# Attention scores packed causally: 384 of 512 columns in each PSUM bank, in sixteen 64x64 products

### What is the reference?

```python
q = (einsum('bsd,dhk->bshk', x, wq) + bq) / sqrt(64)
k = einsum('bsd,dhk->bshk', x, wk) + bk
logits = einsum('bqhd,bkhd->bhqk', q, k)           # 8 x 128 x 128 for one sequence
logits = where(mask, logits, -1e10)                # for 128 tokens: key <= query
weights = softmax(logits, axis=-1)
x = einsum('bhqk,bkhd->bqhd', weights, v)
```

### What does the change do?

Queries are split into a low half (rows 0 to 63) and a high half (64 to 127). A low query never needs a key above 63. So of each head only three quarters of the square are made: the high rows with all 128 keys, the low rows with 64. Two heads share a set of 128 partitions: in `slots`, the high rows of heads of pairs 0 and 1 stand on partitions 0 to 63, those of pairs 2 and 3 on 64 to 127, 128 columns each, and behind them the low rows, 64 columns each. One bank holds 2 x 128 + 2 x 64 = 384 columns. Mask, maximum, exponential and scaling work on the packed rows; the turning writes each piece to its place in the unpacked layout, whose empty quarter is zeroed once at the start. Exponentials stay eight per sequence, four of them 64 columns wide. Maxima become two instructions, inverse sums two per half.

```diff
+HQ = S // 2
+PACK = 2 * S + 2 * HQ
...
+        slots = (slice(0, S), slice(S, 2 * S), slice(2 * S, 2 * S + HQ), slice(2 * S + HQ, PACK))
...
-                    pool.tensor_tensor(probs[par][:, 0:4], probs[par][:, 0:4], inv_sums[par][:, 0:4].unsqueeze(2).broadcast_to([S, 4, S]),
+                    part = probs_p[par][:, 0].rearrange("p (n k) -> p n k", n=6)
+                    pool.tensor_tensor(part, part, inv_sums[par][:, 0].unsqueeze(2).broadcast_to([S, 6, HQ]),
...
-                    for n in range(half * PAIRS, (half + 1) * PAIRS):
-                        ins = nc.scalar.activation(probs[par][:, n], masked[par][:, n], ACT.Exp, bias=neg_max[par][:, n:n + 1],
-                                                   scale=1.0, accum_out=sums[par][:, n:n + 1])
+                    for n in range(4):
+                        ins = nc.scalar.activation(probs_p[par][:, half, slots[n]], masked_p[par][:, half, slots[n]], ACT.Exp,
+                                                   bias=neg_max[par][:, half, n:n + 1], scale=1.0, accum_out=sums[par][:, half, n:n + 1])
...
+            V.memset(ps[HQ:S, PROBST:PROBST + 2], 0.0).then_inc(s_psz, 1)
+
+            def invert(par, e):
+
+                V.reciprocal(inv_sums[par][:, e, 0:4].rearrange("p (a r) -> p a r", a=2), sums[par][:, e, 0:2].unsqueeze(2).broadcast_to([S, 2, 2]))
+                return V.reciprocal(inv_sums[par][:, e, 4:6], sums[par][:, e, 2:4])
...
-                    V.tensor_tensor(masked[par][:], ps[:, SCORES:SCORES + 2].rearrange("p a (n k) -> p (a n) k", n=4),
-                                    causal[:].unsqueeze(1).broadcast_to([S, HEADS, S]), ALU.min).then_inc(masked_ready, 1)
+                    V.tensor_tensor(masked_p[par], ps[:, SCORES:SCORES + 2, 0:PACK], causal[:].unsqueeze(1).broadcast_to([S, 2, PACK]),
+                                    ALU.min).then_inc(masked_ready, 1)
...
-                    V.tensor_reduce(neg_max[par][:], masked[par][:], AX, ALU.max, negate=True).then_inc(max_ready, 1)
+                    V.tensor_reduce(neg_max[par][:, :, 0:2], masked_p[par][:, :, 0:2 * S].rearrange("p e (a k) -> p e a k", a=2), AX, ALU.max, negate=True)
+                    V.tensor_reduce(neg_max[par][:, :, 2:4], masked_p[par][:, :, 2 * S:PACK].rearrange("p e (a k) -> p e a k", a=2), AX, ALU.max,
+                                    negate=True).then_inc(max_ready, 1)
...
-                    V.reciprocal(inv_sums[par][:, 4:8], sums[par][:, 4:8]).then_inc(inv1_ready, 1)
+                    invert(par, 1).then_inc(inv1_ready, 1)
                     dve.wait_ge(inv1_ready, LEAD + b + 1)
-                    V.tensor_tensor(probs[par][:, 4:8], probs[par][:, 4:8], inv_sums[par][:, 4:8].unsqueeze(2).broadcast_to([S, 4, S]),
+                    part = probs_p[par][:, 1].rearrange("p (n k) -> p n k", n=6)
+                    V.tensor_tensor(part, part, inv_sums[par][:, 1].unsqueeze(2).broadcast_to([S, 6, HQ]),
...
+            def turned(e, n):
+
+                bank = ps[:, PROBST + e].rearrange("p (c a q) -> p a c q", c=2, a=2)
+                return bank[:, n, :, HQ:S] if n < 2 else bank[0:HQ, n - 2, :, 0:HQ]
...
-                    cols = slice(j * S, (j + 1) * S)
-                    for pair in range(PAIRS):
-                        for e in range(2):
-                            rows = slice(e * HD, (e + 1) * HD)
-                            ins = T.matmul(ps[:, SCORES + e, pair * S:(pair + 1) * S], qT[gp][rows, pair, cols],
-                                           kT[gp][rows, pair, cols], start=True, stop=True)
+                    carry_wait(pe)
+                    for n in range(4):
+                        high, at = n < 2, j * S
+                        for c in range(2):
+                            for e in range(2):
+                                rows, pair = slice(e * HD, (e + 1) * HD), 2 * c + n % 2
+                                ins = T.matmul(ps[c * HQ:(c + 1) * HQ, SCORES + e, slots[n]], qT[gp][rows, pair, at + high * HQ:at + high * HQ + HQ],
+                                               kT[gp][rows, pair, at:at + (S if high else HQ)], start=True, stop=True)
...
-                    for n in range(PAIRS):
-                        ins = T.transpose(ps[:, PROBST, n * S:(n + 1) * S], probs[par][:, n], ident[:])
+                    for n in range(4):
+                        ins = T.transpose(turned(0, n), probs_p[par][:, 0, slots[n]], ident[:])
```

More of the change, by code:

```diff
@@ L158, in build @@
         ident = sb("ident", [128, 128])
-        causal = sb("causal", [128, 128])
+        causal = sb("causal", [128, PACK]); triangle = sb("triangle", [128, HQ])
         part_code = sb("part_code", [CODES, 1])
@@ L210, in build @@
         masked = [sb(f"masked{i}", [S, HEADS, S]) for i in range(2)]
-        neg_max = [sb(f"neg_max{i}", [S, HEADS]) for i in range(2)]
+        neg_max = [sb(f"neg_max{i}", [S, 2, 4]) for i in range(2)]
         probs = [sb(f"probs{i}", [S, HEADS, S]) for i in range(2)]
-        sums = [sb(f"sums{i}", [S, HEADS]) for i in range(2)]
-        inv_sums = [sb(f"inv_sums{i}", [S, HEADS]) for i in range(2)]
+        sums = [sb(f"sums{i}", [S, 2, 4]) for i in range(2)]
+        inv_sums = [sb(f"inv_sums{i}", [S, 2, 6]) for i in range(2)]
+        masked_p = [t[:].rearrange("p n k -> p (n k)")[:, 0:2 * PACK].rearrange("p (e c) -> p e c", e=2) for t in masked]
+        probs_p = [t[:].rearrange("p n k -> p (n k)")[:, 0:2 * PACK].rearrange("p (e c) -> p e c", e=2) for t in probs]
+        slots = (slice(0, S), slice(S, 2 * S), slice(2 * S, 2 * S + HQ), slice(2 * S + HQ, PACK))
         probsT = sb("probsT", [S, HEADS, S])
@@ L309, in build @@
         silu_in = led_sem("silu_in")
-        s_w1 = sem("s_w1"); s_w2 = sem("s_w2"); s_b1 = sem("s_b1"); s_w1hi = sem("s_w1hi"); s_w1lo = sem("s_w1lo"); s_wrT = sem("s_wrT"); b2_ready = led_sem("b2_ready"); based = led_sem("based")
+        s_w1 = sem("s_w1"); s_w2 = sem("s_w2"); s_b1 = sem("s_b1"); s_w1hi = sem("s_w1hi"); s_w1lo = sem("s_w1lo"); s_wrT = sem("s_wrT"); s_psz = sem("s_psz"); b2_ready = led_sem("b2_ready"); based = led_sem("based")
         s_zero = sem("s_zero"); wait_carried = sem("wait_carried"); s_trash = sem("s_trash")
@@ L438, in _ @@
             link(pool.memset(bias_o[:, D:D2], 0.0))
+            link(pool.memset(triangle[:], HUGE))
+            link(pool.affine_select(out=triangle[:], in_=triangle[:], compare_op=ALU.is_ge, fill=NEG_INF, base=-HQ,
+                                    pattern=[[-1, HQ]], channel_multiplier=1))
+            link(pool.affine_select(out=triangle[:], in_=triangle[:], compare_op=ALU.is_ge, fill=HUGE, base=-HQ,
+                                    pattern=[[0, HQ]], channel_multiplier=1))
+            link(pool.affine_select(out=triangle[:], in_=triangle[:], compare_op=ALU.is_ge, fill=NEG_INF, base=0,
+                                    pattern=[[-1, HQ]], channel_multiplier=1))
+            for t in (*probs, masked[0]):
+                link(pool.memset(t[:].rearrange("p n k -> p (n k)")[:, 2 * PACK:HEADS * S], 0.0))
             link(pool.memset(causal[:], HUGE))
-            link(pool.affine_select(out=causal[:], in_=causal[:], compare_op=ALU.is_ge, fill=NEG_INF, base=0,
-                                    pattern=[[-1, 128]], channel_multiplier=1))
+            for n in (1, 3, 4, 5):
+                link(pool.tensor_copy(causal[:, n * HQ:(n + 1) * HQ], triangle[:]))
             link(pool.memset(ones[:], 1.0))
@@ L846, in step @@
                     dve.wait_ge(scaled0, LEAD + b - 1)
-                    V.reciprocal(inv_sums[par][:, 0:4], sums[par][:, 0:4]).then_inc(inv0_ready, 1)
+                    invert(par, 0).then_inc(inv0_ready, 1)
                 elif kind == "scale1":
                     dve.wait_ge(probs_ready, LEAD + b + 1)
-                    V.reciprocal(inv_sums[par][:, 4:8], sums[par][:, 4:8]).then_inc(inv1_ready, 1)
+                    invert(par, 1).then_inc(inv1_ready, 1)
                     dve.wait_ge(inv1_ready, LEAD + b + 1)
-                    V.tensor_tensor(probs[par][:, 4:8], probs[par][:, 4:8], inv_sums[par][:, 4:8].unsqueeze(2).broadcast_to([S, 4, S]),
+                    part = probs_p[par][:, 1].rearrange("p (n k) -> p n k", n=6)
+                    V.tensor_tensor(part, part, inv_sums[par][:, 1].unsqueeze(2).broadcast_to([S, 6, HQ]),
                                     ALU.mult).then_inc(scaled1, 1)
@@ L1166, in step @@
                     pe.wait_ge(pTb_ready, LEAD + b)
-                    for n in range(PAIRS):
-                        ins = T.transpose(ps[:, PROBST + 1, n * S:(n + 1) * S], probs[par][:, PAIRS + n], ident[:])
+                    for n in range(4):
+                        ins = T.transpose(turned(1, n), probs_p[par][:, 1, slots[n]], ident[:])
                     ins.then_inc(pTb_full, 1)
@@ L1249, in _ @@
                     pe.wait_ge(s_wlo, 1)
+                    pe.wait_ge(s_psz, 1)
                 step(0, st, first=(st[1] == 0))
```

### What did one profiled run look like?

One profiled execution on the slowest core, in us unless ns is written; L12 is line 12 of the kernel. 1 busy time (PEld: TensorE's weight loads), 2 busy tenths in 40 slices (PEclk: granted clock), 3 DMA queues, 4 the chain that ended last, 5 costly groups with the idle time before them and its releaser, 6 DMA issues.

```text
span 1440.3 us, 41566 instructions
## 1 busy us (share of the span) xinstructions
PE 1272.0 (88%) x11004; PEld 1097.0 (76%) x11005; DVE 1207.1 (84%) x3749; ACT 1039.7 (72%) x3358; POOL 906.4 (63%) x1171
## 2 busy tenths in 40 slices
PE   3899999999999999999999999970899997899995
PEld 2677777777777777777777777760899996899995
DVE  5689999899999998999999999862788886788885
ACT  1798888888889888888898898850455553455552
POOL 4235866666576656666666666666476766477775
PEclk9999999999999999999999999985799999899998
DMA  5141110111011101110111111014799998899994
GB/s 169 66 168 32 47 48 32 38 45 43 32 46 39 41 32 46 44 36 32 48 46 32 39 43 45 32 48 167 240 343 333 340 331 321 279 345 338 337 344 163
DMA packets 92542, 188.88 MB, mean 131 GB/s; under 512 B 18420, under 2 KB 38732, under 8 KB 92108
## 3 DMA queue, kind: packets, MB, share of 16 engines
q1 hardware_dynamic: 49276, 63.10, 14.7%
q10 hardware_dynamic: 23376, 80.56, 14.7%
q0 software_dynamic: 19840, 44.62, 8.8%
HBM read 50.85 MB, written 57.44 MB: 75 GB/s over the span
## 4 chain that ended last, share of the span: by engine, by line
PE 28%; DVE 19%; issue 19%; ACT 14%; DMA 9%; POOL 8%; SPq 1%; DVEq 1%; POOLq 0%; ACTq 0%
ACT probs L656 7%; PE ps L1180 6%; PE ps L1190 4%; DVE neg_max L839 4%; ACT v L648 3%; ACT qT L639 3%; PE ps L1085 3%; DVE probsT L843 2%; PE ps L1227 2%; PE ps L1087 2%; PE ps L1086 2%; PE ps L1163 2%; DMA v<-xs 2%; POOL xs L537 2%; DMA kT<-xs 2%
## 5 line engine op out<-in xcount | busy, mean ns | idle before, releaser
L656 ACT ACTIVATE probs<-masked,neg_max 128x128 f32<-128x128 f32 x1024 | 398.5, 393 | 14.2 <-DVE neg_max L839 14.1
L537 POOL DMA_INDIRECT xs<-normed,row x256 | 260.2, 1017 | 79.7 <-issue 68.3
L500 POOL TENSOR_TENSOR probs<-probs,inv_sums 128x512 f32<-128x512 f32 x128 | 133.3, 1041 | 214.8 <-DVE inv_sums L847 214.0
L656 ACT ACTIVATION_READ_ACCUMULATOR probs<-masked,neg_max 128x1 f32 x1024 | 194.0, 189 | 0.0
L1085 PE MATMUL ps<-xT_hi,w_now 128*128 128x256 f32 x576 | 180.0, 312 | 8.2 <-issue 7.6
L835 DVE TENSOR_TENSOR masked<-ps,causal 128x1024 f32<-128x1024 f32 x128 | 155.7, 1216 | 23.3 <-PE ps L1156 10.9
L1180 PE MATMUL ps<-probsT,v 128*64 128x128 f32 x2048 | 141.0, 279 | 32.2 <-DVE probsT L843 29.5
L615 ACT ACTIVATE masked<-ps,w_now 128x256 f32<-128x256 f32 x288 | 120.7, 471 | 65.3 <-PE ps L1087 56.0
L1086 PE MATMUL ps<-xT_lo,w_now 128*128 128x256 f32 x576 | 164.5, 286 | 0.0
L1087 PE MATMUL ps<-xT_hi,w_now 128*128 128x256 f32 x576 | 164.0, 285 | 0.0
L1011 DVE SCALAR_TENSOR_TENSOR probsT<-ps,w_now,masked 128x256 f32<-128x256 f32 x288 | 126.1, 479 | 44.0 <-PE ps L1087 23.7
(11 more groups left out here) (201 smaller groups left out, 3205.1 us busy)
## 6 DMA issues: line engine op xcount, KB each, us to landing
w_now<-w_parts ACTq DMA_DIRECT2D x144, 514.0 KB
v<-xs SPq DMA_DIRECT2D x108, 260.0 KB
kT<-xs SPq DMA_DIRECT2D x36, 260.0 KB
normed<-h SPq DMA_DIRECT2D x32, 256.0 KB, 2.6
pads<-pad_rows SPq DMA_DIRECT2D x8, 520.0 KB, 2.8
xs<-pad_rows SPq DMA_DIRECT2D x8, 520.0 KB, 3.7
xs<-normed,row POOLq DMA_INDIRECT x256, 2.3
xs<-pads SPq DMA_DIRECT2D x12, 260.0 KB, 5.1
```

The costliest lines, as they stand in the source:

```text
L537: pool.indirect_dma_start((xs[0], xs_parts)[k], bass.IndirectOffsetOnAxis(ap=row[par][:, k, j:j + 1].bitcast(U32), axis=0), normed2[par][: ...
L656: ins = nc.scalar.activation(probs[par][:, n], masked[par][:, n], ACT.Exp, bias=neg_max[par][:, n:n + 1], scale=1.0, accum_out=sums[par][: ...
```

### How fast was the old version?

| | us |
|---|---|
| median of three runs | 1444.23 |
| profiled execution, own time | 1442.1 |
| its span in the profile | 1440.3 |
| PE (TensorE matmul) busy | 1272.0 (88%) |
| DVE (VectorE) busy | 1207.1 (84%) |
| ACT (ScalarE) busy | 1039.7 (72%) |
| POOL (GpSimd) busy | 906.4 (63%) |

### What was expected?

A ring of dependent VectorE and TensorE work was taken to bound the attention stage; 0.3 to 0.5 us less VectorE work shortens it some 0.3 us, 30 to 40 us over about 120 turns; allowing for moved waits, 32: 1412 us, range 1384 to 1464.

### What happened to the run time?

Change in run time: -3.1%.

The changed kernel takes 1400.05 us, the median of eight runs (1394.63 to 1406.12); the kernel before took 1445.48 us in the same comparison. The ratio is 0.9687 with a 95% interval of 0.9667 to 0.9707: 3.1%, or 45 us, faster. The profiled execution took 1405.37 us.

The account below looks back on a forecast made before the run.

Parts of the forecast that it names:

- the main mechanism: Attention stage: VectorE's work shortens by 0.3 to 0.5 us a turn, shortening the dependent ring by some 0.3 us.
- The score product: TensorE, attention stage: 32 records instead of 16 take 0.9 to 1.1 us, taken as about 1.1, no change.
- one ring of dependent work that sets every turn: Attention stage: scores, mask, scaling, maximum, PSUM copy, mix, scores bound each 7.14 us turn; it shortens by some 0.3 us.
- The counter-case, 70 ns a record whatever its size: TensorE's score product: 32 records make 2.3 us, 1.1 us more a turn, time near 1490 us; chance of slower 0.23.
- Mask and maximum: VectorE, attention stage: the mask, cut to 768 columns, saves 0.27 us; the maximum, now two instructions, saves 0.12.
- The two further reciprocals: VectorE, attention stage: two more reciprocals of 0.17 us cost at most 0.33 us, part of it outside the ring.
- The scaling: VectorE, attention stage: scaling a quarter less of 1.00 us saves 0.25 us.
- A ring that ends every turn: Attention stage: the dependent ring from one score product to the next, on VectorE and TensorE, bounds the kernel, 7.14 us per sequence.
- The exponentials, off the path: Attention stage: the exponentials get shorter too, but lie off the ring; no size given.
- The setup, hidden: Kernel start: the longer setup on GpSimd hides behind the start; no size given.

### Why was the prediction right?

The forecast was 1412 us, 32 us faster, with a range of 1384 to 1464; the time is 1400.05 us, 45 us faster. The direction holds, and so does the main mechanism, shorter work on VectorE that TensorE no longer has to wait for. One term, the score product, was mis-sized, and the picture of one ring of dependent work that sets every turn was too simple.

The main cause is that both engines which limit the attention stage got shorter work at the same time, and the larger part of the gain came from VectorE and GpSimd. Undone one by one, with the ratio to the kernel before in each case: with the product near its old length and the rest of the change in place, the kernel was 1.9% faster (0.9809, some 28 us); with only the score product short, and VectorE busy for as long as before (6.54 us a turn, 6.52 before), 1.1% (0.9887, some 14 to 16 us); with both, 3.1% (0.9687). The two parts add up: 1.1 + 1.9 = 3.0. The forecast of 32 us was made for the first part alone, with the product unchanged, and is close to its 28; the rest of the 45 us is the product, which it had put at nothing. GpSimd's shorter scaling was not undone apart from VectorE's, so how the 28 us divide between those two is not shown.

- **The score product.** The forecast took it at about 1.1 us, "no change". That is the term that was mis-sized. The product holds TensorE's queue for 0.83 us instead of 1.09: the ratio of 0.76 is close to that of the columns that each part of the array streams, 384 to 512. Over 128 turns, 0.26 us are 33 us on an engine that is 95% busy; about half of that reached the time (14 to 16 us by what the short product brought alone, 17 by what the time lost with it put back). Four kinds of turn alternate, as TensorE does a different extra job in each. The saving counts in full only where TensorE alone sets the turn: in the turn with the narrow embedding product, 6.58 us became 6.32, and stayed 6.32 when VectorE's work was made longer again.
- **The counter-case, 70 ns a record whatever its size.** It didn't come: a record went from 68 to 26 ns. The Trainium skill (TensorEngine Tiling (Array Packing), Key Properties) says that different tiles can load weights and multiply in parallel; the trace agrees, 32 records of 64x64 in 0.83 us against 16 of 64x128 in 1.09. The 1490 us given for this case do not follow from its own sum: 0.7 us over 128 turns are 90 us, which makes 1534 us, or about 1500 with the forecast saving taken off.
- **Mask and maximum.** Forecast savings of 0.27 and 0.12 us. The mask saved 1216 - 947 = 0.27. The maximum's records fell from 1208 to 1078 ns, 0.13, but the two new records overlap: what it holds VectorE for fell from 1.13 to 0.93 us, 0.20. Taking the price of a column from two lengths of the same engine served well; the full fixed price for the second instruction was too much.
- **The two further reciprocals.** Forecast at most 0.33 us. Their records take 134 ns each, but each holds VectorE only about 0.08 us.
- **The scaling.** Forecast 0.25 us, a quarter of its mean; measured 1003 - 835 = 0.17. The mean holds waiting for GpSimd, which doesn't shrink with the columns: unhindered, the scaling fell from 0.69 to 0.56 us. In all VectorE's busy time fell from 6.52 to 6.01 us a turn, 0.51, where the forecast had 0.3 to 0.5.
- **A ring that ends every turn.** This step failed. A further masking of 256 columns in each turn cost 7 us, where a ring through every turn would have cost 51 by the record's 0.41 us or 42 by the 0.33 us that VectorE is held. Both scalings put back cost 7 us too, and the two together 29 (0.9887 against 0.9687). The turn that TensorE alone sets stayed at 6.32 us in all three. That the two cost more together than apart lies mostly in the turn with the wide embedding product: each alone made it shorter (7.34 us each, from 7.48), both made it longer (7.69). There VectorE's scaling took 1.44 us in the changed kernel, 1.12 and 1.14 with one part put back, and 1.45 with both: each part alone moved it against GpSimd's large addition so that less of it was spent waiting, both together hardly did.
- **The exponentials, off the path.** Shown: with 0.2 us a turn given back to ScalarE the kernel took 1402.41 us, no difference.
- **The setup, hidden.** GpSimd's setup ended 3.6 us later (11.69 instead of 8.14 us), and the first score product began at 48.8 us instead of 48.3.

### What carries over to other kernels?

Where two engines are each about 90% busy in a loop of tied turns, only part of a saving on one reaches the time. Here 0.26 us a turn on TensorE, 33 us over 128 turns, brought about half of that; 0.51 us on VectorE, 65 us, brought some 28 together with GpSimd's shorter work; and the two gains added up. Undo parts together and not only one by one: two parts worth 7 us each when put back alone were worth 29 together, because each alone also moved VectorE's scaling against GpSimd's addition. Take what an instruction costs from the distance to the next start, not from its record, where records overlap. When sixteen small products replace eight larger ones, compare what the fullest part of the array streams. Where all parts stream 384 columns the product held the queue for 0.83 us. Where the fullest streams 512 it held it for 1.03 us (the same sixteen products in another layout), 1.05 (twenty products) and 1.09 (the eight before).

### What did the runs show of the hardware?

VectorE's scaling, a product with both inputs in SBUF, depends on what GpSimd is doing. Three stretches of the changed kernel's timeline, VectorE and GpSimd (start and duration in us), first beside a large addition on GpSimd, then beside a small power of four columns that begins ahead of it, then beside one that begins after it:

```profile
510.98 1.35 POOL L527 TENSOR_TENSOR residual<-h,bias_o 128x544 f32<-128x544 f32 x1
511.10 1.64 DVE L877 TENSOR_TENSOR probs<-probs,inv_sums 128x384 f32<-128x384 f32 x1
...
518.24 1.04 POOL L485 TENSOR_TENSOR rstd<-var_eps,minus_half 128x4 f32<-128x4 f32 x1
518.46 0.56 DVE L877 TENSOR_TENSOR probs<-probs,inv_sums 128x384 f32<-128x384 f32 x1
...
533.23 0.56 DVE L877 TENSOR_TENSOR probs<-probs,inv_sums 128x384 f32<-128x384 f32 x1
533.49 1.20 POOL L493 TENSOR_TENSOR rstd<-var_eps,minus_half 128x4 f32<-128x4 f32 x1
```

The same 384 columns took 1.64 us in the first case, ending 0.41 us after GpSimd's addition, and 0.56 us in the second, though GpSimd's instruction there had also begun before it and outlasted it. The Trainium skill (SBUF — State Buffer, Who interferes with whom) says that such a VectorE instruction contends with a GpSimd instruction that reads SBUF, and that whichever issues second is blocked until the other ends. The first stretch agrees with it; the second, where GpSimd's instruction reads SBUF too but is four columns wide, does not, and there the measurement decides: for its recorded time it didn't block. In the third stretch the power, second now, took 1.20 us instead of 1.04. With the scalings 512 columns wide, where VectorE's scaling began 0.06 us ahead of the addition, the scaling took its unhindered 0.69 us and the addition 1.82 instead of 1.35. So a large pair loses time on the engine that starts second; the small power cost a VectorE instruction that followed it by 0.22 us nothing. The recorded spans on GpSimd are rough, so for how much of its 1.04 us the power reads SBUF is not shown.
